# Holding GpSimd's fills and moving five pieces of work forward in an attention and FFN block

**Trace summary.** The page is one execution under the profiler, slowest core; times in us unless marked ns, Lnnn a source line. Parts: engine busy times, 40 slices in busy tenths (PEclk is TensorE's granted clock), DMA queues, the critical chain, the costliest instruction groups (busy, mean ns, idle before and its releaser), DMA issues.

```text
span 72.7 us, 1493 instructions; the slowest of 8 cores (72.0 to 72.7 us)
## 1 busy us (share of the span) xinstructions
PE 64.0 (88%) x547; PEld 48.5 (67%) x547; DVE 53.7 (74%) x152; ACT 34.4 (47%) x78; POOL 24.2 (33%) x38
## 2 busy tenths in 40 slices
PE   5999979799999999999999899999779978588910
PEld 2493639499978889889778555977679745156700
DVE  3000766696993889986996937999999999999950
ACT  0801443632675309959331534987869963200000
POOL 7800333992598000330032024422242043920000
PEclk9999999999999999999999999999999999999996
DMA  0497999995000000000000000000000000000014
GB/s 0 136 242 158 325 256 339 364 359 190 2 0 0 0 0 0 9 0 5 0 0 9 0 0 0 5 0 0 0 9 0 0 0 0 0 0 0 0 38 118
DMA packets 3155, 4.66 MB, mean 64 GB/s; under 512 B 247, under 2 KB 2125, under 8 KB 3149
## 3 DMA queue, kind: packets, MB, share of 16 engines
q1 hardware_dynamic: 3040, 4.49, 21.2%
q10 hardware_dynamic: 109, 0.09, 0.5%
HBM read 4.29 MB, written 0.28 MB: 63 GB/s over the span
## 4 chain that ended last, share of the span: by engine, by line
PE 49%; DVE 33%; issue 5%; ACT 4%; POOL 3%; DVEq 1%; POOLq 0%; ACTq 0%
PE pair L283 12%; PE pair L225 7%; PE pair L298 5%; DVE sl L784 4%; PE pair L232 4%; PE pair L255 3%; PE pair L311 3%; DVE amx L810 3%; PE pair L281 3%; PE pair L397 3%; PE pair L263 2%; DVE hq L839 2%; DVE sl L810 2%; DVE u L832 2%; PE pair L323 2%
## 5 line engine op out<-in xcount | busy, mean ns | idle before, releaser
L225 PE MATMUL pair<-const-bfloat16-1.0 128*128 128x512 bf16 x49 | 16.6, 421 | 0.8 <-PEq L1036 0.8
L283 PE MATMUL pair<-k,qblk 128*128 128x69 f32 x80 | 12.5, 288 | 0.0
L283 PEld LDWEIGHTS pair<-k,qblk 128*128 128x128 f32 x80 | 11.6, 192 | 0.1
L353 PE MATMUL pair<-xdT,w 128*128 128x138 f32 x64 | 10.7, 289 | 1.0 <-ACT xdT L535 0.8
L353 PEld LDWEIGHTS pair<-xdT,w 128*128 128x128 f32 x64 | 9.4, 190 | 2.6 <-ACT xdT L535 1.4
L281 PE MATMUL pair<-causal,rows 69*128 69x69 bf16 x40 | 7.9, 198 | 0.7 <-DVE yb L691 0.7
L522 ACT ACTIVATE pT<-pair 69x552 f32<-69x552 f32 x8 | 5.0, 627 | 7.0 <-PE pair L298 7.0
L974 POOL TENSOR_TENSOR h<-att,yb 69x256 f32<-69x256 f32 x4 | 3.0, 747 | 15.2 <-DVE att L720 15.2
L966 POOL TENSOR_TENSOR qblk<-q,small 128x552 f32<-128x552 f32 x6 | 7.2, 1215 | 2.3 <-ACT q L509 2.2
L225 PEld LDWEIGHTS pair<-const-bfloat16-1.0 128*128 128x128 bf16 x49 | 4.9, 105 | 3.9 <-issue 2.1
L548 ACT ACTIVATE sl<-pair,small,taps_w 128x138 f32<-128x138 f32 x16 | 6.8, 457 | 0.3 <-PE pair L353 0.2
(11 more groups left out here) (91 smaller groups left out, 118.9 us busy)
## 6 DMA issues: line engine op xcount, KB each, us to landing
xin<-in_x SPq DMA_DIRECT2D x4, 256.0 KB, 5.3
w<-in_w1T SPq DMA_DIRECT2D x1, 1024.0 KB, 9.8
w<-in_w2T SPq DMA_DIRECT2D x1, 1024.0 KB, 11.8
wqk<-in_wqkT SPq DMA_DIRECT2D x2, 256.0 KB, 6.4
wv<-in_wvT SPq DMA_DIRECT2D x1, 256.0 KB, 7.9
big<-in_late SPq DMA_DIRECT2D x1, 162.5 KB, 7.2
out<-res SPq DMA_DIRECT2D x1, 128.0 KB
fb<-in_bands SPq DMA_DIRECT2D x1, 99.0 KB
```

The costliest lines, as they stand in the source:

```text
L225: pe.matmul(bank[at], nc.const_aps.tensor(1.0, (P, P), BF16), nc.const_aps.tensor(1.0, (P, 512), BF16), start=True, stop=True, skip_group_ ...
L283: mm = pe.matmul(bk[:, c * T:(c + 1) * T], qblk[:, m, j, c * P:(c + 1) * P], k[:, m, tok(j)], start=False, stop=c == QC - 1, skip_group_ch ...
L353: mm = pe.matmul(bank[FFN_BANKS[n % len(FFN_BANKS)]][:, 0:width(g)], w1[:, c, m * P:(m + 1) * P], xdT[:, c, toks(g)], start=c == 0, stop=c ...
```

**Starting point.**

| what | value |
|---|---|
| median of 3 runs | 74.66 us (74.66 to 74.73) |
| profiled execution | 74.77 us, span 72.7 us |
| TensorE (PE) busy | 64.0 us, 88% |
| VectorE (DVE) busy | 53.7 us, 74% |
| ScalarE (ACT) busy | 34.4 us, 47% |
| GpSimd (POOL) busy | 24.2 us, 33% |
| chain that ended last | PE 49%, DVE 33%, issue 5%, ACT 4%, POOL 3% |
| one warm-up matmul of keep_clock on that chain, at 10.41 us | 0.22 us |

**Computes.**

```
h = two wavelet steps over the time axis of x      # (32, 256, 256) -> (32, 69, 256)
h = h + attention(layernorm(h))                    # 16 heads of 16, causal, softmax
h = h + ffn(layernorm(h))
# ffn: bit_linear 256 -> 1024, depthwise convolution of 3 taps, silu, bit_linear 1024 -> 256
# bit_linear: each token is scaled by 127 / max|x| and rounded; weights are rounded to -1, 0, 1
```

**Patch.** GpSimd's fills of units 2 to 7 wait until VectorE's two are done. VectorE adds the bias of batch 2 ahead of the shift of batch 3 and fills unit 1 ahead of the bias of batch 3; ScalarE keeps q and k of unit 1 ahead of the norm of batch 3. VectorE takes unit 7's maximum and shift ahead of batch 1's second norm, and it adds batch 2's residual itself, which GpSimd did before. TensorE turns xd of batch 1 and makes the first FFN tile ahead of the last turn of the attention output; ScalarE keeps xd 1 ahead of that output. One warm-up matmul is added and some are taken out or moved.

```diff
@@ tensor
             scores(0)
+            keep_clock(1, 6)
             turn_xn(2)
...
             values(6)
-            keep_clock(2, 3)
+            keep_clock(1, 3)
+            turn_xd(1)
             values(7)
-            keep_clock(3, 3)
+            pe.wait_ge(xdT_done, 1)
+            keep_clock(1, 2)
+            hidden(0, 0)
             turn_o(3)
-            turn_xd(1)
-            keep_clock(1, 0)
-            for m in range(4):
+            for m in range(1, 4):
                 hidden(0, m)
                 keep_clock(1, 0)
@@ scalar
             first_norm(2)
-            first_norm(3)
             keep_qk(0, 2)
             keep_qk(0, 3)
+            first_norm(3)
...
             exponentials(7)
+            keep_xd(1)
             keep_o(3)
-            keep_xd(1)
@@ vector
             def second_stats(j):
 
-                stats(h1[:, j], h_st, h_mv, h_ve, h_stat, h_mean, h1_done, h_var, j)
+                kept, n = (h1_dve, 1) if j == 2 else (h1_done, min(j + 1, 3))
+                stats(h1[:, j], h_st, h_mv, h_ve, h_stat, h_mean, kept, n, h_var, j)
+
+            def residual(j):
+
+                dve.wait_ge(o_att, j + 1)
+                dve.tensor_tensor(h1[:, j], att[:, j], yb[:, j], ALU.add).then_inc(h1_dve, 1)
...
             fill(0)
+            add_bias(2, 2)
             first_shift(3)
-            add_bias(2, 2)
+            fill(1)
             add_bias(3, 3)
-            fill(1)
             add_bias(0, 3)
...
             second_stats(1)
-            second_norm(1)
             largest(7)
             shift(7)
+            second_norm(1)
             quantise(1)
             attended(2)
+            residual(2)
             second_stats(2)
@@ gpsimd
             pool.wait_ge(c_early, 16)
+            pool.wait_ge(q_dve, BY_DVE)
             for unit in range(BY_DVE, UNITS):
                 fill(unit)
             for j in range(B):
-                residual(j)
+                if j != 2:
+                    residual(j)
                 root(h_rs, h_ve, h_var, h_rstd, j)
```

More of the change, by code:

```diff
@@ L161, in build @@
         oT_pe, oT_kept, o_pe, o_rinv, o_att = sem("oT_pe"), sem("oT_kept"), sem("o_pe"), sem("o_rinv"), sem("o_att")
-        h1_done, h_stat, h_mean, h_var, h_rstd = sem("h1_done"), sem("h_stat"), sem("h_mean"), sem("h_var"), sem("h_rstd")
+        h1_done, h1_dve, h_stat, h_mean, h_var, h_rstd = sem("h1_done"), sem("h1_dve"), sem("h_stat"), sem("h_mean"), sem("h_var"), sem("h_rstd")
         x2_done, x2_max, a_clip, a_scale = sem("x2_done"), sem("x2_max"), sem("a_clip"), sem("a_scale")
@@ L664, in _, with stats @@
         def _(dve):
-            def stats(src, st, mv, ve, count, counted, kept, var_ready, j):
-                dve.wait_ge(kept, j + 1)
+            def stats(src, st, mv, ve, count, counted, kept, n, var_ready, j):
+                dve.wait_ge(kept, n)
                 dve.bn_stats(st[:, j], src).then_inc(count, 1)
@@ L679, in first_stats @@
             def first_stats(j):
-                stats(bank[j][0:T, 0:C], y_st, y_mv, y_ve, y_stat, y_mean, y_pe, y_var, j)
+                stats(bank[j][0:T, 0:C], y_st, y_mv, y_ve, y_stat, y_mean, y_pe, j + 1, y_var, j)
             def first_shift(j):
```

**Outcome.** Run time went down by 0.85%.

The changed kernel takes 74.10 us (median of four runs, 74.08 to 74.30) against 74.69 for the kernel before: a ratio of 0.9915, 95% interval 0.9886 to 0.9945, or 0.41 to 0.85 us saved. The prediction was 73.9 us, range 73.4 to 74.4.

What follows compares the result with a forecast made beforehand. TensorE's wait for the first score tile bounds the kernel early, VectorE's saturated run from 45.4 us later. That run starts 0.75 us sooner, early gain included: 74.66 − 0.75 gives 73.9 us, range 73.4 to 74.4.

Steps and rivals of the forecast that it cites:

- The early term: Before the first score tile: bias add follows first fill, scores 0.46 us sooner, added warm-up matmul returns 0.22, net 0.25.
- The middle term: Unit 7's maximum moved forward: last score transposes 0.7 us sooner, VectorE's saturated run 0.75 sooner, early gain included.
- The way to the other side: Batch 1's quantised tile late, TensorE stalls over a microsecond ahead of last attention output: 75.1 us; slower 0.08.
- The step that failed: GpSimd's held first fills start near 14.9 instead of 13.8: free, units wanted from 22 us, nothing there speeds the path.

Runs made afterwards that it cites:

- the early part alone: Kernel before with only GpSimd's hold, batch 2's bias, unit 1's fill, q and k moved, one warm-up matmul added: ratio 0.9955, median 74.47 us.

**Why the prediction was right, and where a step of it failed.**

**The main cause.** Two of the moved items make the gain: the bias of batch 2 ahead of a shift that waits for GpSimd, and unit 7's maximum ahead of batch 1's normalisation. From VectorE's third wavelet statistics to its reciprocal of batch 3 (the stretch) the kernel took 34.44 us before and 33.71 after. With the residual, the turn of batch 1's quantised tile (xd 1) and the FFN tile put back, so that these two and the rest of the early part remain, it took 33.78; with unit 7's maximum alone put back, 34.1; with the early part alone, 34.18; with the bias swap alone, 34.00. The two as a pair, without the rest of the early part, were not run.

**The early term was right.** The prediction let the scores start 0.46 us sooner and took off 0.22 for the added warm-up matmul, 0.25 net. The first part of the stretch, up to unit 6's maximum, lost 0.26, and the early part by itself saved 0.26 of the whole stretch. TensorE is busy without a gap from 16 to 34 us, so the start is kept. The swap of bias and shift alone, without that matmul, saved 0.43: the other early items give back 0.17, and 0.18 is what the warm-up matmul adds between the first scores and the second unit's (1.88 us for 1.70). So the early move of VectorE's fill of unit 1, and the hold that it needs, have no gain of their own to show.

**The middle term was right.** The prediction had unit 7's shift end near 39.7 and the saturated run of VectorE start 0.75 us sooner in all. The shift ended at 39.63, the last score transposes came at 40.09 instead of 40.85, now held by TensorE's own work and not by VectorE, and the stretch lost 0.73. That batch 2's residual on VectorE would be worth little, because VectorE next waits for TensorE's last turn of the attention output, held too: it, the turn and the FFN tile are together worth 0.06 to 0.07 us. The way to the other side, a stall of over a microsecond because batch 1's quantised tile comes late, did not come: the tile was ready at 41.53, and TensorE turned it at 42.05 with 0.16 us idle ahead of it.

**The step that failed** is on the hold, which lets GpSimd's fills wait for VectorE's two. That it is free was right: alone, in the kernel before, it changes nothing (ratio 1.0004). That nothing there speeds the path was wrong. The change also starts VectorE's fill of unit 1 about a microsecond sooner, just when GpSimd's fills would start. Without the hold that fill took 2.57 us instead of 0.72 on six of eight cores, the second unit's scores waited for it, and the stretch was 34.63 us on five of these cores, 0.92 over the changed kernel and 0.19 over the kernel before. The time was 2.2% over the kernel before (1.5% to 2.9%), but the slowest core had a lower clock besides, so that figure is not the price of the hold alone. The hold protects a move; on its own it is not a gain. The profile before had hinted at it: GpSimd's power took 1.19 us beside VectorE's fill of unit 0 and 0.55 us elsewhere, and its first two fills 1.10 and 1.72. The prediction took the shift's wait of 0.44 us for that power as given and did not ask what makes the power long, nor what happens when GpSimd is the one that starts first. On one core of the run with the hold alone VectorE's fill came 0.30 us late; the power took 0.54 us, the shift did not wait, and the stretch was 34.20: the wait that the bias swap steps around comes of the same collision.

**The size.** 73.9 us was forecast, 74.10 measured: 0.59 us by the medians, 0.64 by the ratio, 0.73 within the engines' work. The interval of the ratio, 0.41 to 0.85 us, covers both 0.73 and the forecast 0.75. VectorE's tail is unchanged: 13.48 us of work in 13.90 before and after. From the reciprocal of batch 3 to the end of the span it is 27.9 or 28.0 us on every core of both kernels, so the whole 0.73 reaches the span's end. The tenth that is missing by the ratio lies ahead of the stretch or outside the span, and whether it is spread or real was not settled.

**What to carry to other kernels.**

When an instruction is moved forward, look at what runs on the engine beside it at the new time, above all a VectorE operation with two SBUF inputs next to GpSimd's; a wait that only keeps the two apart can be what the move needs. Ask first whether the move is worth making: here the fill that needed the wait had no gain to show, and moving the bias add alone, with no wait added, saved 0.43 us. A buffer's release that stands in a queue behind a wait for another engine is a cheap thing to move. And of a bundle of moves, the ones that count are those whose wait ends last: here two queue swaps gave nearly all, and three larger rearrangements 0.06 to 0.07 us.

**What the runs showed of the hardware.**

VectorE's and GpSimd's fills (128x552, both inputs in SBUF) hold each other up, and the loss goes mostly to one side. In the kernel before, two of them start within 0.03 us of each other:

```profile
15.02 1.72 POOL L966 TENSOR_TENSOR qblk<-q,small 128x552 f32<-128x552 f32 x1
...
15.05 0.72 DVE L697 TENSOR_TENSOR qblk<-q,small 128x552 f32<-128x552 f32 x1
```

VectorE's stays at 0.72 us and GpSimd's takes 1.72 instead of 1.10. GpSimd's power, whose row starts 0.07 us ahead of VectorE's first fill, takes 1.19 instead of 0.55. Without the hold, VectorE's first fill began 0.36 and 0.11 us ahead of GpSimd's on two cores: it took 0.72 and 0.73 us, and GpSimd's 1.33 and 1.59. On the other six GpSimd was first by 0.19 us at the second fill: its two fills stay at 1.10 us each and VectorE's 0.72 becomes 2.57. The Trainium skill, page "SBUF — State Buffer", section "Who interferes with whom", says that a VectorE instruction with two SBUF inputs contends with a GpSimd instruction that reads SBUF, and that issue order decides who blocks. The traces agree where one fill leads the other by 0.11 us or more; in the two rows where GpSimd's starts 0.03 and 0.07 us ahead, it was GpSimd that lost. VectorE's cast (69x69, one input) took 1.32 us with the bias swap alone on one core, though its row starts 0.16 us ahead of GpSimd's fill.

What was not expected is how long. Had VectorE waited for GpSimd's first fill alone, it would have ended at 13.52 + 1.10 + 0.72 = 15.34 us; it ended at 13.71 + 2.57 = 16.28, near the end of the second fill (13.52 + 2.17 = 15.69) and its own 0.72. So two GpSimd instructions that follow each other closely kept VectorE out through both. On two other cores, where VectorE's fill began 0.84 and 1.27 us after GpSimd's first, it took only 1.08 and 0.91 us and came in between the two, and GpSimd's second took 1.59 and 1.60. What decides between these two outcomes was not tried.
